# Reordered loads, row writes on another queue, and a later third output tile in a two-layer graph kernel

## What was changed

- The right-hand columns (768 to 1353) of adjT tiles 0 and 1, 293 KB each, are loaded after tile 6 instead of after tile 2, into the buffer square, and are both cast by VectorE at its step 8. The waits of the loads of tiles 4 to 6 and the order of the column sums (SUM_ORDER) follow from that.
- The loads of pairs, bits and const32 wait until tile 10 has landed.
- All broadcasts of low_bits are issued one after the other (objects, then subjects); before, six of the eight stood between the row writes.
- The row writes to zrows are issued by POOL, each before the subtraction of the tile before it, and no longer by SP.
- The filter's products begin at step 8 of the second layer (before: 12), the last sums stand at step 47 (before: 51).
- Three output tiles are formed ahead of the correction (before: four); tile 3 follows after the first correction product, and CLOSE_UP loses its 7.

```diff
@@ -63,9 +63,9 @@
 CHUNK = [sum(j * UC >= e1 for _, e1 in OBJECTS) for j in range(UN)]
 WARM = 9
 CATCH_UP = 6
-CLOSE_UP = (3, 5, 7)
-FILTER_AT = [12 + (3 * j) // 2 for j in range(UN)]
-SUMS_AT = 51
+CLOSE_UP = (3, 5)
+FILTER_AT = [8 + (3 * j) // 2 for j in range(UN)]
+SUMS_AT = 47
 AT = [10, 14, 17, 32, 34, 38, 51, 58]
 ZB = 4
 ZMEAN, ZVAR, ZROOT, ZDEG = range(D, D + 4)
@@ -75,6 +75,7 @@
 G1 = 6
 NB = 6
 SEEN_FIRST = (3, 5, 7)
+SUM_ORDER = (3, 4, 5, 6, 7, 8, 0, 1, 9, 10)
 REREAD = {0: 0, 1: 1, 2: 2, 6: 0, 8: 1, 4: 3, 10: 2}
 FIRST = [(0, 3 * P), (3 * P, G1 * P)]
 
@@ -578,6 +579,7 @@
         tx = sb("tx", [P, 2, D])
         a_sum = tx[:, :, :].rearrange("p a n -> p (a n)").bitcast(F16)[:, 0:N]
         z = sb("z", [P, ZB, ZW])
+        rest = [square[:, t * (N - G1 * P):(t + 1) * (N - G1 * P)] for t in range(2)]
         again = [x_agg[:, KT * D // 2 + k * N:KT * D // 2 + (k + 1) * N] for k in range(2)]
         again += [z[:, :, :].rearrange("p a n -> p (a n)")[:, 0:N], scratch[:, 3584:3584 + N]]
         same_first = x216[:, 0, 0:3, :].rearrange("p a n -> p (a n)")[:, 0:N]
@@ -834,12 +836,12 @@
 
         def adj_count(k):
 
-            return arrived(range(k % STAGES, k + 1, STAGES))
+            return arrived(range(k % STAGES if k % STAGES >= 2 else k % STAGES + STAGES, k + 1, STAGES))
 
         def again_count(k):
 
             mine = [t for t in REREAD if REREAD[t] == REREAD[k]]
-            return arrived(range(REREAD[k], KT, STAGES)) + arrived(mine[:mine.index(k) + 1])
+            return adj_count(max(range(REREAD[k], KT, STAGES))) + arrived(mine[:mine.index(k) + 1])
 
         @block.sync
         def _(sp):
@@ -860,19 +862,18 @@
                 rows_of_x(k)
                 if k == 4:
                     sp.wait_ge(a16_act, 2)
-                    sp.wait_ge(a16_ok, 3)
-                if k == 5:
-                    sp.wait_ge(a16_act, 3)
+                if 5 <= k <= 6:
+                    sp.wait_ge(a16_ok, k - 4)
                 if k >= 7:
-                    sp.wait_ge(a16_act, k - 3)
+                    sp.wait_ge(a16_act, k - 4)
                 if k - STAGES in SEEN_FIRST:
                     sp.wait_ge(adj_same, SEEN_FIRST.index(k - STAGES) + 1)
                 tile(k, 0, N, adj_in[k % STAGES])
-                if k == 2:
-                    tile(1, G1 * P, N, adj_in[1])
-                    tile(0, G1 * P, N, adj_in[0])
                 if k == 6:
+                    for t in range(2):
+                        sp.dma_start(rest[t], adjT[t * P:(t + 1) * P, G1 * P:N]).then_inc(adj_first_in[2 * t], 16)
                     sp.dma_start(pc_i, pairs_c).then_inc(pairs_c_in, 16)
+            sp.wait_ge(adj_in[(KT - 1) % STAGES], adj_count(KT - 1))
             sp.dma_start(pair_i[:, :], pairs.rearrange("(p c) t -> p (c t)", p=FP)).then_inc(pairs_in, 16)
             sp.dma_start(bits16[:, :, :], bits.rearrange("p (q n) -> p q n", n=P)).then_inc(pairs_in, 16)
             sp.dma_start(c32[:, :], const32).then_inc(const_in, 16)
@@ -887,28 +888,21 @@
 
             def subjects(n):
                 if n == 0:
-                    sp.wait_ge(a16_act, KT)
+                    sp.wait_ge(a16_act, KT - 1)
                     sp.wait_ge(adj_same, len(SEEN_FIRST))
                     sp.wait_ge(adj_checked, 1)
                 e0, e1 = OBJECTS[n]
-                sp.dma_start(sub_low[:, e0:e1], low_bits[0:1, e0:e1].to_broadcast([P, e1 - e0])).then_inc(low_in[n], 16)
-
-            objects(0)
-            objects(1)
+                sp.dma_start(sub_low[:, e0:e1], low_bits[0:1, e0:e1].to_broadcast([P, e1 - e0])).then_inc(pairs_c_in, 16)
+
+            for n in range(len(OBJECTS)):
+                objects(n)
+            for n in range(len(OBJECTS)):
+                subjects(n)
             sp.wait_ge(coef_ok, 1)
             with nc.allow_non_contiguous_dma(reason="one column"):
                 sp.dma_start(zrows[0:(KT - 1) * P, ZDEG:ZW].rearrange("(t p) o -> p (t o)", p=P),
                              deg[:, 0:KT - 1]).then_inc(deg_out, 16)
                 sp.dma_start(zrows[(KT - 1) * P:N, ZDEG:ZW], deg[0:KREM, KT - 1:KT]).then_inc(deg_out, 16)
-
-            for i in range(KT):
-                sp.wait_ge(zrow_ok, i + 1)
-                for r0, r1 in pieces(i):
-                    sp.dma_start(zrows[i * P + r0:i * P + r1, 0:ZDEG], z[r0:r1, i % ZB, 0:ZDEG]).then_inc(zrow_out[i % ZB], 16)
-                if i < 2:
-                    objects(2 + i)
-                elif i < 6:
-                    subjects(i - 2)
 
             def once_more(k):
                 slot = REREAD[k]
@@ -956,10 +950,16 @@
                 did.did(ins)
                 did.wait(pool)
 
-            for i in range(KT):
-                r = krows(i)
-                pool.wait_ge(x2_hi, i + 1)
-                g.tensor_tensor(x216[0:r, 1, i, :], x2[0:r, i, :], x216[0:r, 0, i, :], ALU.subtract).then_inc(x2_lo, 1)
+            for i in range(KT + 1):
+                if i < KT:
+                    pool.wait_ge(zrow_ok, i + 1)
+                    for r0, r1 in pieces(i):
+                        g.dma_start(zrows[i * P + r0:i * P + r1, 0:ZDEG], z[r0:r1, i % ZB, 0:ZDEG]).then_inc(zrow_out[i % ZB], 16)
+                if i >= 1:
+                    r = krows(i - 1)
+                    pool.wait_ge(x2_hi, i)
+                    g.tensor_tensor(x216[0:r, 1, i - 1, :], x2[0:r, i - 1, :], x216[0:r, 0, i - 1, :],
+                                    ALU.subtract).then_inc(x2_lo, 1)
 
             pool.wait_ge(pairs_in, 32)
             link(g.tensor_copy(pair_f[:, :, :], pair_i[:, :].rearrange("p (c t) -> p t c", t=2)))
@@ -1047,13 +1047,12 @@
             act.wait_ge(small_ok, 2)
             high_x(1)
             high_x(2)
-            act.wait_ge(adj_in[1], adj_count(1))
-            cast(1, G1 * P, N)
             for k in range(3, KT):
                 high_x(k)
                 act.wait_ge(adj_in[k % STAGES], adj_count(k))
                 cast(k, 0, N)
             act.wait_ge(adj_in[1], adj_count(9))
+            act.wait_ge(a16_ok, 4)
             check_adj(9, adj32[1], 0)
 
             act.wait_ge(coef_ok, 1)
@@ -1237,17 +1236,18 @@
 
             low_x(0)
 
-            def sum_adj(k):
+            def sum_adj(n):
+                k = SUM_ORDER[n]
                 r = krows(k)
-                dve.wait_ge(a16_ok, 3)
-                dve.wait_ge(a16_act, max(k + 1, 3))
-                if k > 1:
-                    dve.wait_ge(sum_ok, k - 1)
-                v.tensor_tensor(a_sum[0:r, :], a16[0:r, 0, :] if k == 1 else a_sum[0:r, :], a16[0:r, k, :],
+                dve.wait_ge(a16_ok, 2 if n < 6 else 4)
+                dve.wait_ge(a16_act, max(k, 3))
+                if n:
+                    dve.wait_ge(sum_ok, n)
+                v.tensor_tensor(a_sum[0:r, :], a_sum[0:r, :] if n else a16[0:r, 2, :], a16[0:r, k, :],
                                 ALU.add).then_inc(sum_ok, 1)
 
             def cast(k, c0, c1):
-                v.tensor_copy(a16[:, k, c0:c1], adj32[k][:, c0:c1]).then_inc(a16_ok, 1)
+                v.tensor_copy(a16[:, k, c0:c1], rest[k] if c0 else adj32[k][:, c0:c1]).then_inc(a16_ok, 1)
 
             def same_adj(k, source, junk, done):
                 if done:
@@ -1261,13 +1261,17 @@
             low_x(2)
             dve.wait_ge(adj_in[2], adj_count(2))
             cast(2, 0, N)
-            dve.wait_ge(adj_in[0], adj_count(0))
-            cast(0, G1 * P, N)
             for k in range(3, KT):
                 low_x(k)
-                if k == 3:
-                    sum_adj(1)
-                sum_adj(k - 1)
+                if k >= 4:
+                    sum_adj(k - 4 if k < 10 else 8)
+                if k == 8:
+                    for t in range(2):
+                        dve.wait_ge(adj_first_in[2 * t], 32)
+                        cast(t, G1 * P, N)
+                if k == 9:
+                    sum_adj(6)
+                    sum_adj(7)
                 if k in SEEN_FIRST:
                     dve.wait_ge(adj_in[k % STAGES], adj_count(k))
                     same_adj(k, adj32[k % STAGES], same_first, SEEN_FIRST.index(k))
@@ -1277,7 +1281,7 @@
                     link(v.tensor_tensor(pc_i, pc_i, pc_t, ALU.add))
                     link(v.tensor_tensor(pc_i, pc_i, ones7[0:FC, :].to_broadcast([FC, 2 * FP]), ALU.bitwise_and))
                     v.tensor_copy(pc_low, pc_i).then_inc(low_ok, 1)
-            sum_adj(KT - 1)
+            sum_adj(9)
 
             def off_diagonal():
                 dve.wait_ge(sum_ok, KT - 1)
@@ -1300,7 +1304,7 @@
                 v.tensor_scalar(chunk, chunk, place[:, 0:1], None, ALU.is_equal).then_inc(obj_ok, 1)
 
             def hits(j):
-                dve.wait_ge(low_in[CHUNK[j]], 32)
+                dve.wait_ge(pairs_c_in, 16 + 16 * len(OBJECTS))
                 dve.wait_ge(hit_ps, j + 1)
                 v.scalar_tensor_tensor(one_obj[:, j * UC:(j + 1) * UC], sub_low[:, j * UC:(j + 1) * UC], place[:, 0:1],
```

(7 more changed lines are left out.)

## The computation

```python
def layer0(x, adj, pairs, Wq, bq, Wk, bk):      # 8 heads of 64
    q, k = x[sub] @ Wq.T + bq, x[obj] @ Wk.T + bk
    scores = zeros((8, n, n)).at[:, sub, obj].set((q * k).sum(-1) / 8)
    scores = where(adj == 0, -inf, scores); diagonal = 1e-7
    return (softmax(scores, axis=2).sum(0) / 8) @ x

def layer1(x, adj, W, b):
    return relu((adj @ x) @ W.T + b)

x = layernorm(x + layer0(x, ...))
x = layernorm(x + layer1(x, ...))
```

## Baseline

| what | value |
|---|---|
| median of 3 runs | 182.59 us (180.43 to 182.65) |
| the profiled execution | 182.73 us, span 180.8 us |
| TensorE busy | 166.5 us (92%) |
| VectorE, ScalarE, GpSimd busy | 122.4, 97.5, 50.8 us |
| granted TensorE clock, mean | 0.995 of full speed |
| 24 to 27 us: DMA engines' busy share, rate | 1.05, 414 GB/s |
| 29 to 31 us: the same | 1.02, 187 GB/s |
| 162 to 181 us: TensorE, VectorE busy | 12.17, 14.05 us |

### Profiler output for the unedited kernel

One profiled execution on the slowest core, in us unless ns is written; L12 is line 12 of the kernel. 1 busy time (PEld: TensorE's weight loads), 2 busy tenths in 40 slices (PEclk: granted clock), 3 DMA queues, 4 the chain that ended last, 5 costly groups with the idle time before them and its releaser, 6 DMA issues.

```text
span 180.8 us, 2713 instructions
## 1 busy us (share of the span) xinstructions
PE 166.5 (92%) x940; PEld 83.9 (46%) x940; DVE 122.4 (68%) x323; ACT 97.5 (54%) x161; POOL 50.8 (28%) x59
## 2 busy tenths in 40 slices
PE   7896899799999988999999999999999999999950
PEld 2342344344544534455655444696545344444540
DVE  2359888559848998887994659222888513499991
ACT  5325684844944759999982371103232153358851
POOL 0000000000633456882387207000000022546620
PEclk9999999999999999999999999999999999999997
DMA  5999999575999627994799104600000000033343
GB/s 152 342 402 341 380 403 258 144 237 104 216 406 372 232 98 168 405 324 129 222 346 281 44 4 120 209 1 4 0 0 2 0 0 4 0 116 116 116 170 106
DMA packets 14245, 31.53 MB, mean 174 GB/s; under 512 B 4119, under 2 KB 4575, under 8 KB 14228
## 3 DMA queue, kind: packets, MB, share of 16 engines
q1 hardware_dynamic: 13588, 29.83, 49.7%
q0 software_dynamic: 640, 1.49, 3.0%
HBM read 25.70 MB, written 5.61 MB: 173 GB/s over the span
## 4 chain that ended last, share of the span: by engine, by line
PE 51%; DVE 23%; DMA 16%; ACT 3%; issue 3%; SPq 2%; DVEq 0%
PE f_psum L1651 24%; DMA f_stage<-in_adjT 12%; PE f_psum L1779 10%; DVE f_st L1344 6%; DMA zrows<-f_z 4%; PE f_psum L1747 4%; DVE f_z L1370 3%; PE f_psum L1588 3%; DVE f_z L1560 3%; PE f_psum L1685 3%; PE f_psum L1677 2%; DVE f_scratch L1300 2%; PE f_psum L1806 1%; ACT f_a L1032 1%; DVE f_z L1346 1%
## 5 line engine op out<-in xcount | busy, mean ns | idle before, releaser
L1588 PE MATMUL f_psum<-f_x_agg,f_a 128*128 128x512 f16 (+3 forms) x242 | 53.7, 380 | 4.0 <-ACT f_a L1032 3.3
L1651 PE MATMUL f_psum<-f_a,f_x 128*128 128x512 f16 (+3 forms) x264 | 56.0, 354 | 0.0
L1588 PEld LDWEIGHTS f_psum<-f_x_agg,f_a 128*128 128x128 f16 (+3 forms) x242 | 23.4, 99 | 33.6 <-ACT f_a L1032 5.7
L1651 PEld LDWEIGHTS f_psum<-f_a,f_x 128*128 128x128 f16 (+1 forms) x264 | 25.1, 97 | 20.9 <-issue 0.9
L962 POOL TENSOR_TENSOR f_x<-f_x 128x512 f16<-128x512 f32 (+1 forms) x11 | 12.7, 1157 | 58.3 <-ACT f_x L1076 58.3
L1779 PE MATMUL f_psum<-f_w,f_x_agg 128*128 128x512 f16 x120 | 27.4, 379 | 0.0
L1011 POOL TENSOR_TENSOR f_x<-f_x,f_scratch 128x512 f32<-128x512 f32 (+1 forms) x11 | 13.9, 1268 | 45.6 <-ACT f_scratch L1171 45.6
L1032 ACT ACTIVATE f_a<-f_stage 128x1354 f16<-128x1354 f32 (+3 forms) x11 | 12.4, 1126 | 11.2 <-DMA f_stage<-in_adjT 11.2
L1779 PEld LDWEIGHTS f_psum<-f_w,f_x_agg 128*128 128x128 f16 x120 | 11.7, 98 | 13.7
L1305 DVE SCALAR_TENSOR_TENSOR f_scratch<-f_stage,f_c,f_psum 128x400 f16<-128x400 f16 x25 | 14.8, 629 | 2.5 <-PE f_psum L1677 2.5
L1344 DVE BATCH_NORM_STATS2 f_st<-f_z 128x6 f32<-128x512 f32 (+1 forms) x21 | 14.6, 694 | 0.7
(11 more groups left out here) (244 smaller groups left out, 213.6 us busy)
## 6 DMA issues: line engine op xcount, KB each, us to landing
f_stage<-in_adjT SPq DMA_DIRECT2D x8, 677.0 KB, 7.9
f_x_agg<-in_adjT SPq DMA_DIRECT2D x4, 677.0 KB, 5.8
zrows<-f_z SPq DMA_DIRECT2D x10, 257.5 KB, 3.8
f_x<-in_x SPq DMA_DIRECT2D x10, 256.0 KB, 7.3
out<-f_stage SPq DMA_DIRECT2D x10, 256.0 KB, 2.0
f_scratch<-low_bits SPq DMA_DIRECT2D x3, 600.0 KB, 5.4
f_stage<-low_bits SPq DMA_DIRECT2D x3, 600.0 KB, 7.7
f_shared<-in_wT SPq DMA_DIRECT2D x1, 1024.0 KB, 6.2
```

The lines of the kernel that those rows point to most:

```text
L1588: last = mm(psum[0:m, L0_BANK[i], :], a16[0:r, k, i * P:i * P + m], x16[0:r, h, k, :], start=(k == 0 and h == 0), stop=(k == KT - 1 and h ...
L1651: last = mm(psum[:, A_BANK[n % 6], 0:w], x216[0:r, h, k, t * P:(t + 1) * P], a16[0:r, k, c0:c0 + w], start=(k == 0 and h == 0), stop=(k == ...
```

## On the chip

Change in run time: +3.1%.

The changed kernel took 187.51 us, median of 4 runs (186.34 to 188.76), against 182.62 us for the kernel before (4 runs, 180.43 to 183.48). The ratio is 1.031, 95% interval 1.018 to 1.0441: slower by 3.1%. The ratio compares only executions within 1.5% of the fastest of their kernel, which leaves out the one of 183.48 us, so it is not the quotient of the two medians (1.027). That the changed kernel is slower is clear; that it is slower by over 2% is not. The profiled execution took 186.34 us, its span is 184.5 us (before 180.8), the mean granted TensorE clock 0.978 (before 0.995).

What follows compares the result with a forecast made beforehand. The prediction took TensorE to bound the kernel, busy for 166.5 of the 180.8 us span. Load stage 1.0, filter 1.3 and output 0 summed to 2.3 us off 182.59, so 180.3 us, range 178.2 to 182.8.

Steps and rivals of the forecast that it cites:

- the one on the filter: Second layer's first hits: row writes on POOL's queue and a filter four steps earlier remove most TensorE waiting there, 1.3 us.
- The way that was named as the strongest on the other side: First hits: POOL's writes land slowly among broadcasts, VectorE some 4 us later, 186.5 us; slower by over 2% had chance 0.05.
- The load stage: Waits for adjT casts: tile 9 lands sooner because 687 KB of other loads no longer overlap it, 1.0 us.
- The output stage: Output tiles and correction: TensorE arrives near 148.8, still doesn't wait, and its own work ends the tail, 0 us.

## Review

### Why the prediction was wrong

The forecast was 180.3 us, 2.3 us faster than before; measured were 187.51 us against 182.62, a ratio of 1.031.

**The main cause.** The change moves the row writes of z, 257.5 KB each, from SyncE's queue to GpSimd's and issues eight broadcasts, 5.1 MB, in one go beside them. The row writes then took 6.3 us to land (median) and not 3.8, the first one 6.7 and not 3.6. Each frees one of only four z buffers, so VectorE's z of the last tile came 29.8 us after the first and not 26.4, while TensorE came 1.8 us earlier from the load stage. TensorE stood still for 4.8 us at the filter's first product, its granted clock fell to the lower level, and it was busy for 3.0 us more with the same products. With two more z buffers and the queues and broadcasts left as changed the kernel took 179.39 us against 181.77, although its row writes landed even later (7.0 us); with the row writes and broadcasts issued by SyncE as before the ratio was 0.998 (over all ten executions the medians were 183.84 against 182.85 us). That is the proof that the late buffers are the cause. What makes them late is in the first place GpSimd's queue: with the pace of SyncE's broadcasts and loads put back and the row writes left on GpSimd the kernel stayed 2.0% slower than before. The other part, 1.1% by the ratios, is the crowd of broadcasts; the intervals of the two kernels overlap, so its size is uncertain.

**The step that failed** is the one on the filter. It held that, with the row writes on GpSimd's queue, VectorE would no longer be late for the first hits, and that 1.3 us of waiting would go. Instead the wait for z at the first hit grew from 0.5 to 4.8 us. The step reasoned about the order within SyncE's queue (a row write stands behind a broadcast) and did not ask what the same write would meet in another queue. Two things it met are in the traces.

First, another queue brought no other engines. In the trace of the kernel before, the DMA engines' share was 1.01 from 45 to 57 us: they were full whoever issued, so a second queue could only share them. The Trainium skill says in "DMA: Bandwidth & Descriptors", section "Issuing engines are not separate DMA queues", that transfers of all issuing engines run on the same 16 engines and interleave. The traces agree: in the changed kernel, from 46 to 51 us, GpSimd's queue had 37.8% of the engines and SyncE's 63.1%.

Second, GpSimd's writes began to move late. In the changed kernel the first was issued at 42.04 us and moved no packet before 45.75. It was not only the crowd: with the pace of SyncE's transfers put back, a row write that GpSimd issued at 43.58 moved nothing until 47, while SyncE's queue used 29.7% of the engines. Why it starts late is not shown.

The step also rested on a misread row: 7.42 us is the time from the issue of a row write to its landing. VectorE stood idle for only 1.8 and 1.5 us in the kernel before, ahead of the z of tiles 5 and 6, so there was less to win than it seemed.

**The way that was named as the strongest on the other side** was this one: row writes slow among the broadcasts, z buffers freed late, VectorE some 4 us late, 186.5 us. Mechanism and time were close: z of the last tile came at 67.11 us and not 65.43, only 1.7 us later, but TensorE was there earlier and the clock fell, which made 187.5 us. It was given 5%. It deserved far more, because it follows from rows that were at hand: a row write had already taken 7.42 us among fewer broadcasts, and of the 7.6 us in which four z buffers come round (1.9 us a tile) 3.9 pass before the row write is issued, so 3.7 us are left for it to land.

**The clock was in no term of the sum.** The kernel before waited 0.5 and 1.1 us at this place and kept its clock at 1.00. In the changed kernel a stand of 4.8 us was followed by a clock of 0.50 from 67 to the 74th us, which cost about 3.0 us on top of the wait, about as much as the growth of the waits themselves (3.2 us). The Trainium skill, "TensorE: Matmul & The Clock Gate", section "What's actually happening", names the same two levels, 1.2 GHz after idleness and 2.4 GHz when busy; by that rule a new wait costs more than its own length, and the traces agree.

**The load stage** was predicted at 1.0 us and gave 1.8 us (the products of the second group start at 36.49 and not 38.28 us). The mechanism was another. Tile 9 was to land sooner because other loads no longer overlap it. The chain of the changed kernel (start us, us, what) shows instead that it took longer but was issued earlier:

```profile
18.11 0.93 DVE f_x L1255
19.04 0.48 issue
19.67 10.25 DMA f_stage<-in_adjT
29.95 1.34 ACT f_a L1032
31.33 5.03 PE f_psum L1592 x22
```

It took 10.25 us from issue to landing, before 9.56, but was issued at 19.67 and not at 22.26, since VectorE checked the tile in its buffer 2.7 us earlier. This gain is not in every execution: of the eight profiles of kernels with the new load order, six start the second group between 36.2 and 36.7 us, two at 38.05 and 38.12.

**The output stage** was counted as 0 on the ground that TensorE's own work ends the tail. The correction was indeed ready, and no wait arose. But the ground was wrong: in the kernel before VectorE set the pace of tiles 3 to 9, one per 1.84 us without a gap from 161.00 us on, while in the changed kernel it starts them in time and waits for TensorE at the last two (0.61 and 1.11 us). That is the likely source of the 0.65 us won there; it was read from the two traces and not tried by itself.

### What to carry to other kernels

Before a transfer is moved to another queue, look at the share of the DMA engines in that stretch: where it is at 1, the other queue shares the same engines, and what is issued there can begin to move later than in its turn behind the old neighbours (here up to 5 us after the issue). Ask next what the landing frees, and compare the time to landing with the time that the ring of buffers gives it, counted from the issue (here 3.7 us); where they are close, another buffer is worth more than another queue (here 2 of them turned 3.1% slower into 1.3% faster). And when TensorE is to arrive earlier at a shared point, check that its partner arrives earlier too, since a wait of some microseconds can also bring the clock down.

### What the runs showed of the hardware that was not expected

- A stand of TensorE of 4.8 us was followed by a granted clock of 0.50 from 67 us into the 74th. In the kernel with the row writes on SyncE, waits of 1.8 and 1.1 us, with 5 products between them, brought such a fall too, during the second wait, and so did waits of 0.9 and 1.1 us in one execution with the filter at step 12 besides. The profiled execution of the kernel before had 0.5 and 1.1 us and no fall, but one of thirteen of its executions had a mean clock of 0.972 and took 185.05 us: it stands close to the edge.
- A row write from GpSimd's queue, 257.5 KB, landed in 2.4 us at best and 8.1 us at worst in one execution. Among SyncE's transfers its first packets moved 2.0 to 5.3 us after the issue in the cases looked at, in one of them with SyncE's queue at only 29.7% of the engines. Once moving, GpSimd's queue had 37.8% and 46.6% of the engines in windows of 5 and 4 us, beside broadcasts.
- The releaser named for a wait on several semaphores was wrong three times out of four at the z buffers; the wait was dated rightly, and the issue time plus the landing time of the row write found the true one.
